# First attention: maxima of up to 1024 columns in two slots of two banks, scores in three single banks, value products in halves, another chunk order

### What is the reference?

```python
x = L0_attn_x                                   # (1, 2048, 256)
x = x + 0.5 * _L0_ffn_ref(_layernorm(x), ...)
x = x + _L0_attn_ref(_layernorm(x), Wq, bq, Wk, bk, Wv, bv, Wo, bo)
x = x + 0.5 * _L0_ffn_ref(_layernorm(x), ...)
x = x + 0.5 * _L1_ffn_ref(_layernorm(x), ...)
x = x + _L1_attn_ref(_layernorm(x), ...)
x = x + 0.5 * _L1_ffn_ref(_layernorm(x), ...)

def _L0_attn_ref(...):                          # N_HEADS 16, N_KV_HEADS 2, D_HEAD 16
    scores = jnp.einsum('bqkgd,bskd->bkgqs', Qg, K) / sqrt(16)
    scores = jnp.where(causal, -jnp.inf, scores)
    attn = jax.nn.softmax(scores, axis=-1)
    out = jnp.einsum('bkgqs,bskd->bqkgd', attn, V).reshape(Bx, Tx, C)
    return out @ Wo + bo
```

### What does the change do?

The row maxima are taken over pieces of up to 1024 columns, in two slots of two banks each; where fewer than 513 columns are left, one instruction takes two heads, and under 257 four. The 640 instructions of before become 304. Scores go to three single banks in turn, and ScalarE takes a unit's four heads in three instructions. The diagonal of the second scores is no longer masked by products on TensorE: GpSimd sets it to zero in the exponentials. The value products of a unit are made in two halves of the query columns, with a score and a piece of maxima between them. The first four heads' chunks run in ascending order as before, then all others in descending order of length with the heads innermost. Rows are turned after 3 later pieces at the start (before, 4).

```diff
+SLOT0 = 2 * CHUNK
+def max_pieces(j, qt):
+    length = (qt + 1) * P
+    rest = length % SLOT0
+    heads = 4 if 0 < rest <= CHUNK // 2 else 2 if 0 < rest <= CHUNK else 1
+    return [(j, qt, h, 1, k0, SLOT0) for k0 in range(0, length - rest, SLOT0) for h in range(QUAD)] \
+        + [(j, qt, h, heads, length - rest, rest) for h in range(0, QUAD if rest else 0, heads)]
...
-    chunks = [(g, c) for g in range(QUADS) for c in (range(CHUNKS) if g + 1 < QUADS else range(CHUNKS)[::-1])]
+    chunks = [(0, c) for c in range(CHUNKS)] + [(g, c) for c in range(CHUNKS)[::-1] for g in range(1, QUADS)]
...
-    BANKS = 3
-    BEHIND = 4
+    BEHIND = 3
...
+    def groups(cls, u):
+        return {0: ((0, 2), (2, 1), (3, 1)), 1: ((0, 2), (2, 1), (3, 1)), 2: ((0, 1), (1, 2), (3, 1))}[u % cls.SCORES]
...
-        score_ps = m.ps("score_ps", [P, 2, 2, CHUNK])
-        ring_ps = m.ps("ring_ps", [P, BANKS, CHUNK])
+        score_ps = m.ps("score_ps", [P, SCORES, CHUNK])
+        ring_ps = m.ps("ring_ps", [P, SLOTS, 2, CHUNK])
...
+            for u, (j, kt) in enumerate(plan.units):
+                if plan.diagonal(u):
+                    off = (kt - CT * plan.chunks[j][1]) * P
+                    pool.wait_ge(exped, SCORES + (u + 1) * QUAD)
+                    block_of = prob[:, u % plan.RING, :, off:off + P]
+                    pool.affine_select(out=block_of, in_=block_of, compare_op=ALU.is_ge, fill=0.0, base=0,
+                                       pattern=[[0, QUAD], [1, P]], channel_multiplier=-1).then_inc(cut, 1)
...
-                dve.tensor_reduce(part[:, qt, h, kc:kc + 1], ring_ps[:, i % BANKS, 0:w], AX.X, ALU.max) \
-                   .then_inc(ring_used, 1)
+                to = part[:, qt, h:h + heads, k0 // SLOT]
+                tile = ring_ps[:, i % SLOTS, :, :]
...
+                dve.tensor_reduce(to, tile, AX.X, ALU.max).then_inc(ring_used, 1)
...
-                for pair in range(2):
-                    act.wait_ge(scored, u * 2 + pair + 1)
-                    act.activation(prob[:, u % plan.RING, 2 * pair:2 * pair + 2, off:CHUNK],
-                                   score_ps[:, pair, :, off:CHUNK], ACT.Exp, scale=SCALE).then_inc(exped, 1)
+                for h, heads in plan.groups(u):
+                    bank = (u * QUAD + h) % SCORES
+                    act.wait_ge(scored, u * QUAD + h + heads)
+                    act.activation(prob[:, u % plan.RING, h:h + heads, off:CHUNK],
+                                   score_ps[:, bank:bank + heads, off:CHUNK], ACT.Exp, scale=SCALE) \
+                       .then_inc(exped, heads)
...
+                for h in range(h0, h0 + heads):
+                    rows = slice(h % 2 * HALF, h % 2 * HALF + MAX0)
+                    bank = h % 2 if heads > 1 else 0
+                    first = h // 2 * w if heads == 4 else 0
+                    for at in range(0, w, CHUNK):
...
+                        ins = pe.matmul(slot[:, bank, first:first + to], qs[rows, 2 * g + h // 2, qt * P:(qt + 1) * P],
+                                        ks[rows, g // 2, k0 + at:k0 + at + to], start=True, stop=not last)
+                        if last:
+                            ins = masked(slot[:, bank, first + to - P:first + to], h % 2, MASK_QK)
+                        bank += 1
...
-                if diagonal:
-                    for h in range(2):
-                        ins = masked(score_ps[:, pair, h, off:off + P], h, MASK_KQ)
...
+                middle = (off + CHUNK) // 2
+                at = slice(off, middle) if half == 0 else slice(middle, CHUNK)
+                if half == 0:
+                    pe.wait_ge(exped, SCORES + (u + 1) * QUAD)
+                    if plan.diagonal(u):
+                        pe.wait_ge(cut, plan.diagonals_to(u))
...
                 if u < UNITS:
                     score(u, 0)
+                    score(u, 1)
                 for n in tiles[0:1]:
                     max_tile(n)
                 if u < UNITS:
-                    score(u, 1)
-                for n in tiles[1:3]:
+                    score(u, 2)
+                if plan.LAG <= u < plan.STEPS:
+                    weigh(u - plan.LAG, 0)
+                if u < UNITS:
+                    score(u, 3)
+                for n in tiles[1:2]:
                     max_tile(n)
                 if plan.LAG <= u < plan.STEPS:
-                    weigh(u - plan.LAG)
-                for n in tiles[3:]:
+                    weigh(u - plan.LAG, 1)
+                for n in tiles[2:]:
                     max_tile(n)
```

More of the change, by code:

```diff
@@ L678, in _, with diagonal, diagonals_to @@
                     ins.then_inc(v_done, 1)
+SLOT0 = 2 * CHUNK
[5 more added lines that the diff above has]
+        + [(j, qt, h, heads, length - rest, rest) for h in range(0, QUAD if rest else 0, heads)]
 class Attn0Plan:
-    chunks = [(g, c) for g in range(QUADS) for c in (range(CHUNKS) if g + 1 < QUADS else range(CHUNKS)[::-1])]
+    chunks = [(0, c) for c in range(CHUNKS)] + [(g, c) for c in range(CHUNKS)[::-1] for g in range(1, QUADS)]
     units = [(j, kt) for j, (g, c) in enumerate(chunks) for kt in range(CT * c + CT)]
-    tiles = [(j, CT * c + t, kc, h) for j, (g, c) in enumerate(chunks) for t in range(CT) for kc in range(c + 1)
-             for h in range(QUAD)]
+    SLOT, SLOTS = SLOT0, 2
+    SCORES = 3
+    tiles = [piece for j, (g, c) in enumerate(chunks) for t in range(CT) for piece in max_pieces(j, CT * c + t)]
+    MOST = -(-T // SLOT)
     LAG = 2
     RING = 4
-    BANKS = 3
-    BEHIND = 4
+    BEHIND = 3
     AHEAD = 4
     starts = [u for u, (j, kt) in enumerate(units) if kt == 0]
-    ends = [n + 1 for n, (j, qt, kc, h) in enumerate(tiles) if (qt % CT, kc, h) == (CT - 1, qt // CT, QUAD - 1)]
+    ends = [n + 1 for n, (one, after) in enumerate(zip(tiles, tiles[1:] + [(len(tiles),)])) if after[0] > one[0]]
     STEPS = len(units) + LAG
+    @classmethod
+    def groups(cls, u):
+        return {0: ((0, 2), (2, 1), (3, 1)), 1: ((0, 2), (2, 1), (3, 1)), 2: ((0, 1), (1, 2), (3, 1))}[u % cls.SCORES]
+    @classmethod
+    def diagonal(cls, u):
+        j, kt = cls.units[u]
+        return kt >= CT * cls.chunks[j][1]
+    @classmethod
+    def diagonals_to(cls, u):
+        return sum(cls.diagonal(v) for v in range(u + 1))
     @classmethod
@@ L753, in attn0 @@
     ring = plan.ring()
-    UNITS, BANKS = len(plan.units), plan.BANKS
-    LATE = next(n for n, (j, qt, kc, h) in enumerate(plan.tiles) if qt >= TILES // 2)
+    UNITS, SLOT, SLOTS, SCORES = len(plan.units), plan.SLOT, plan.SLOTS, plan.SCORES
+    LATE = next(n for n, (j, qt, h, heads, k0, w) in enumerate(plan.tiles) if qt >= TILES // 2)
     IDENT, MASK_QK, MASK_KQ = range(3)
@@ L758, in attn0 @@
         m = Core(nc, stack, "attn0_")
-        part = m.sb("part", [P, TILES, QUAD, CHUNKS])
+        part = m.sb("part", [P, TILES, QUAD, plan.MOST])
         mx = m.sb("mx", [P, P])
@@ L774, in attn0 @@
         exped = m.sem("exped")
+        cut = m.sem("cut")
         weighed = m.sem("weighed")
@@ L789, in _ @@
             for j, (g, c) in enumerate(plan.chunks):
-                sp.wait_ge(ring_used, BANKS + ring["rows", j] + 1)
+                sp.wait_ge(ring_used, SLOTS + ring["rows", j] + 1)
                 for h in range(QUAD):
@@ L799, in _ @@
         def _(dve):
-            dve.sem_inc(ring_used, BANKS)
+            dve.sem_inc(ring_used, SLOTS)
             dve.wait_ge(part_blank, 2)
             def reduce_max(n):
-                j, qt, kc, h = plan.tiles[n]
+                j, qt, h, heads, k0, w = plan.tiles[n]
                 c = plan.chunks[j][1]
-                w = min(CHUNK, (qt + 1) * P - kc * CHUNK)
                 i = ring["tile", n]
@@ L815, in reduce_max @@
                 dve.wait_ge(ring_done, i + 1)
-                dve.tensor_reduce(part[:, qt, h, kc:kc + 1], ring_ps[:, i % BANKS, 0:w], AX.X, ALU.max) \
-                   .then_inc(ring_used, 1)
+                to = part[:, qt, h:h + heads, k0 // SLOT]
+                tile = ring_ps[:, i % SLOTS, :, :]
+                if heads == 4:
+                    tile = tile[:, :, 0:2 * w].rearrange("p b (e w) -> p b e w", e=2)
+                    to = to.rearrange("p (e b) -> p b e", e=2)
+                elif heads == 2:
+                    tile = tile[:, :, 0:w]
+                else:
+                    tile = tile.rearrange("p b w -> p (b w)")[:, 0:w]
+                    to = to[:, 0:1]
+                dve.tensor_reduce(to, tile, AX.X, ALU.max).then_inc(ring_used, 1)
                 if n + 1 == plan.ends[j]:
@@ L820, in reduce_max @@
                         dve.wait_ge(ring_done, ring["rows", j - 1] + 1)
-                    dve.wait_ge(ring_used, BANKS + i + 1)
+                    dve.wait_ge(ring_used, SLOTS + i + 1)
                     dve.tensor_reduce(mx[:, 0:QUAD * CT].rearrange("p (h t) -> p t h", t=CT),
-                                      part[:, CT * c:CT * c + CT, :, 0:c + 1], AX.X, ALU.max, negate=True) \
```

(57 more changed lines are left out.)

### What did one profiled run look like?

How to read it: one execution, slowest core, us unless ns; L and a number is a source line. 1 busy time by engine, 2 the same in 40 slices (tenths; PEclk the granted TensorE clock), 3 DMA queues, 4 the chain that set the end, 5 groups by cost and what they waited for, 6 DMA issues and landing times. The chain is left out here.

```text
span 2264.4 us, 44662 instructions
## 1 busy us (share of the span) xinstructions
PE 1980.6 (87%) x17088; PEld 1213.7 (54%) x17088; DVE 1665.9 (74%) x3520; ACT 1139.1 (50%) x1674; POOL 983.9 (43%) x854
## 2 busy tenths in 40 slices
PE   4669999998559979995899999999999999979898
PEld 3323333333445544442566666666666666768555
DVE  6569889984775668885887888878788888612665
ACT  1415666687424422331566666666666666710332
POOL 0000000000204415662587888877788888810132
PEclk8758999999759989996999999999999999989899
DMA  1240000000220003455387686657776674262000
GB/s 50 51 66 1 2 1 2 1 1 9 69 94 1 1 19 112 121 157 139 57 113 76 76 113 76 76 76 108 76 76 75 80 76 57 48 232 85 1 19 19
DMA packets 207235, 142.33 MB, mean 63 GB/s; under 512 B 128428, under 2 KB 181052, under 8 KB 202176
## 3 DMA queue, kind: packets, MB, share of 16 engines
q1 hardware_dynamic: 202768, 137.58, 35.6%
q10 hardware_dynamic: 4272, 2.10, 0.4%
HBM read 76.06 MB, written 46.53 MB: 54 GB/s over the span
## 5 line engine op out<-in xcount | busy, mean ns | idle before, releaser
L1702 POOL TENSOR_TENSOR attn_low<-attn_prob,attn_high 128x1024 f16<-128x1024 f32 (+2 forms) x448 | 604.6, 1369 | 168.0 <-ACT attn_prob L1818 159.5
L1818 ACT ACTIVATE attn_high<-attn_shift 128x1024 f16<-128x1024 f32 (+2 forms) x448 | 320.9, 716 | 321.1 <-DVE attn_shift L1774 252.2
L1870 PE MATMUL attn_o_ps<-attn_v,attn_high 128*128 128x129 f16 x2176 | 390.7, 220 | 36.3 <-DVE attn_att L1745 25.5
L816 DVE TENSOR_REDUCE attn_part<-attn_ring_ps 128x1 f32<-128x512 f32 (+3 forms) x640 | 349.2, 603 | 70.0 <-PE attn_ring_ps L891 56.5
L1871 PE MATMUL attn_o_ps<-attn_v,attn_high 128*128 128x128 f16 x2176 | 391.0, 221 | 1.2 <-issue 1.1
L1872 PE MATMUL attn_o_ps<-attn_v,attn_low 128*128 128x129 f16 x2176 | 390.1, 219 | 0.0
L1731 DVE TENSOR_REDUCE attn_part<-attn_max_ps 128x1 f32<-128x512 f32 x384 | 262.0, 686 | 102.3 <-PE attn_max_ps L1835 90.1
L878 ACT ACTIVATE attn_prob<-attn_score_ps 128x1024 f32<-128x1024 f32 (+3 forms) x320 | 269.5, 897 | 127.9 <-PE attn_score_ps L936 70.1
L1774 DVE TENSOR_TENSOR attn_shift<-attn_score_ps,attn_row 128x1024 f32<-128x1024 f32 (+1 forms) x376 | 304.1, 823 | 23.5 <-PE attn_score_ps L1851 17.8
L1818 ACT ACTIVATE attn_prob<-attn_shift 128x1024 f32<-128x1024 f32 (+2 forms) x448 | 316.2, 706 | 0.0
L1835 PE MATMUL attn_max_ps<-attn_kk,attn_q 128*128 128x512 f16 (+3 forms) x640 | 226.6, 356 | 43.8 <-DMA attn_kk<-qk_scr 15.4
(11 more groups left out here) (214 smaller groups left out, 3204.3 us busy)
## 6 DMA issues: line engine op xcount, KB each, us to landing
qk_scr<-qkv_qk SPq DMA_DIRECT2D x80, 256.0 KB, 2.8
attT_scr<-attn_attT SPq DMA_DIRECT2D x64, 256.0 KB, 2.6
wo_attT<-attT_scr SPq DMA_DIRECT2D x16, 1024.0 KB, 8.1
attn_row<-row_scr SPq DMA_DIRECT2D x62, 256.0 KB, 3.7
attn_q<-qk_scr SPq DMA_DIRECT2D x14, 1024.0 KB, 14.9
v_scr<-qkv_v SPq DMA_DIRECT2D x16, 256.0 KB, 3.2
a_qs<-q_scr SPq DMA_DIRECT2D x12, 256.0 KB, 9.2
f_wqkv_raw<-in_wqkv SPq DMA_DIRECT2D x1, 3072.0 KB, 10.6
```

Source lines behind the costliest of these rows:

```text
L816: dve.tensor_reduce(part[:, qt, h, kc:kc + 1], ring_ps[:, i % BANKS, 0:w], AX.X, ALU.max) \
L1702: ins = pool.tensor_tensor(low[:, u % plan.RING, s, off:CHUNK], prob[:, u % 2, s, off:CHUNK], high[:, u % plan.RING, s, off:CHUNK], ALU.su ...
L1818: ins = act.activation(out, shift[:, u % 2, s, off:CHUNK], ACT.Exp, scale=SCALE)
L1870: pe.matmul(o_ps[:, t, 0:VO], ph, vh, start=start, stop=False, skip_group_check=True)
```

### How long did it take before?

| what | before |
| --- | --- |
| median of three runs | 2260.91 us |
| profiled execution | 2266.24 us, span 2264.4 us |
| busy over the span: PE, DVE, ACT, POOL | 1980.6, 1665.9, 1139.1, 983.9 us |
| busy from 152 to 563 us (411 us, the first attention): PE, DVE, ACT, POOL | 393.13, 342.97, 277.11, 0.00 us |
| granted TensorE clock in 152 to 563 us | 0.95 |
| busy from 540 to 563 us (23 us): PE, DVE, ACT | 19.50, 5.64, 16.61 us |

### Did it help?

Run time went up by 8.3%.

The changed kernel takes 2445.39 us (median of four runs, 2441.57 to 2460.13) where the kernel before takes 2262.16 us: a ratio of 1.0828, 95% interval 1.0771 to 1.0886, so it is 8% slower. The ratio is that of the fast runs alone, without one of 7442.99 us of the kernel before. The profiled execution spans 2442.4 us. The first attention, from just ahead of its first exponentials (156 us in both) to its end, lasted from about 152 to 563 us; now it lasts to 733 us. From there to the end both take much the same: 2264.4 - 563 = 1701 us before, 2442.4 - 733 = 1709 us after. The time went into the stage that was changed.

A forecast was written before the change was run, and what follows sets the result against it. The prediction took VectorE to pace most of the first attention, about 411 us: 17 us off units it paces, less 2 us net loss elsewhere, made 15 us off, 2246 us, range 2220 to 2270.

The forecast's parts named there:

- VectorE sets the pace: First attention, away from the diagonal: twelve maxima back to back in 7.54 us, so a unit of four takes at least 2.51 us.
- 33 us were to come off VectorE: First attention: 304 maxima instructions instead of 640, 336 fewer at 0.098 us each, take 33 us off VectorE.
- 98 ns of fixed cost a maximum: VectorE's maxima: of 628 ns each, 530 are columns at 1.035 ns a column and about 98 are fixed.
- 0.19 us off each of some 90 units: Units VectorE paces: two 1024-column maxima need about 2.32 us, 0.19 less; over about 90 units 17 us off.
- the lost pairing of scores: TensorE, first attention: the third and fourth score lose their partner in the other row half; no separate size given.
- The strongest way to the other side: TensorE limits full units at 2.66 us where 2.51 stood, 17 us more: 2278 us; no chance of its own given.
- Value products in halves: TensorE: two halves cost up to 0.22 us more per unit, some 20 us over 160 units if about half is hidden.
- The loss of the mask products: TensorE loses the scores' 512 mask products, 49.0 us of busy time that largely overlaps the rest.

### Why was the prediction wrong?

The forecast was 2246 us with a range of 2220 to 2270, and the kernel takes 2445.39 us. The main cause is TensorE's clock. Before, it was granted 0.95 of full speed over the stage; after, it was granted 0.50, 1.2 GHz, from 262 to 505 us with TensorE busy for all of those 243 us, so three of the four longest chunks took 80 to 81.5 us each, where such a chunk took 38.6 before. What this hangs on is the maximum over 1024 columns of one head: its two products lie in the same row half of the array and run one after another, on 48 of its 128 rows. With the same 1024 columns taken as 512 of two heads, in the two row halves, and all else kept, the clock was 0.98 in those chunks, they took 40 to 44 us and the kernel 2279.48 us. With the one-head maxima kept and a useless product on all 128 rows put before each, the clock was 1.00 in those chunks and the kernel got faster, 2408.13 us. There a long chunk took 57.1 us; an added product held the next back by 0.27 us, 8.6 us over the 32 of a chunk, so that without them it would take an estimated 48.5 us at full clock. Of the 40 us between 81.5 and the 41.4 us of two-head maxima, some 33 are then the clock and 7 the overlap that was lost. The four longest chunks together took 290.9 us with one-head maxima and 166.4 us with two-head ones, so 124 of the 166 us that the two-head maxima give back lie there.

The one-head maxima do not decide the clock alone. With them kept and the value products made whole again, one longest chunk ran at 1.00 in 50.1 us and the next at 0.50 in 76.1 us. That the clock falls for want of a partner in the other row half fits the runs, and none shows it by itself.

- VectorE sets the pace, and fewer, larger maxima relieve it: this held in direction, as the wait of TensorE's weight loads for VectorE fell from 139.1 to 7.1 us. The size was off: 33 us were to come off VectorE, and its maxima's busy time fell from 349.2 to 335.4 us, 13.8 us. The forecast took 98 ns of fixed cost a maximum from a row of twelve back to back. Five 1024-column maxima back to back took 5.74 us, 1.15 us each, as reckoned; but most of them now wait for their products, and all 160 over one head took 1224 ns in the mean.
- The sum took 0.19 us off each of some 90 units (a unit is one chunk by 128 keys), which needs TensorE to do a unit in about 2.3 us: this is the step that failed. The sum took every product at the full clock, as in the rows of before. It had the lost pairing of scores as a small remark and the lost pairing of the maxima not at all, and it had no term for the clock. In the slow stretch a unit took 5.22 us.
- The strongest way to the other side named TensorE as the new limit, split products and unpaired scores in strict order, at 2.66 us a unit and 2278 us. The engine was right, and what it lacked was the clock: at a granted 1.00 three shorter chunks of 12 units took 31.2 to 32.1 us, against 29.6 to 30.3 us with two-head maxima, 0.1 to 0.2 us a unit, near the 0.15 us of that rival.
- Value products in halves were to cost up to 0.22 us a unit. Their busy time came out so: 0.64 + 0.64 us in halves against 1.07 us whole, at full clock. But it was not lost time. With two-head maxima, the kernel with whole value products was slower, 2338.71 against 2279.48 us: with three score banks TensorE waits for ScalarE ahead of the fourth score, 83.1 us against 17.2, and the first half of the value products fills that gap. With one-head maxima the kernel with whole value products took 2401.82 us, with the low clock for a shorter time; so there the halves did cost, by way of the clock.
- The loss of the mask products and the other chunk order do not bring the low clock alone: both are in the kernel of 2279.48 us.

What sets the low clock off and ends it is not explained to the last step. Turning the kernel before to take its 512-column maxima head after head left clock and time as they were (0.94 over the stage, 2270.20 us); there many of the single products still started beside a score, which may be why. Nor was it tried what leaves the kernel with two-head maxima 0.7% behind the one before; its waits of scores for ScalarE, 117.2 us on the weight loads where the kernel before has 34.1, point to the three score banks.

### What carries over to other kernels?

Where products use only half of TensorE's rows, look at what runs beside each of them before you merge work for another engine: split a larger reduction so that its products fall into different row halves. When a matmul-heavy stage is reordered, check the granted clock by stretch first, since a busy share of 100% can be an engine at half speed. A term for the clock belongs in the forecast of any change to which products run side by side, above all where the kernel before already begins the stage at 1.2 GHz, as here (0.50 from 152 to 180 us).

### What did the runs show of the hardware?

TensorE was granted 1.2 GHz for 243 us while the profile counts it busy for all of them. The Trainium skill, "TensorE: Matmul & The Clock Gate", Part 1: The HAM clock gate, says that a monitor passes either half or all of the clock's pulses, by how busy the engine has lately been. The two levels agree with the 0.50 and 1.00 here; that half was granted through 243 us in which the profile counts the engine busy throughout does not fit busy time as the profile counts it. So the busy time of a profile does not tell which level is granted. The clock of the changed kernel fell and rose in the midst of work, with TensorE busy at least 93% of each stretch around (windows: the stretch and its length, then PE busy; the clock is third from the end):

```profile
255.00:260.00 5.00, 4.78 (x50) 1.59 (x43) 3.98 (x5) 3.18 (x6) 0.63 (x1) 1.00 0.01 3
260.00:265.00 5.00, 4.67 (x36) 1.56 (x36) 3.33 (x4) 3.88 (x6) 0.00 (x0) 0.65 0.00 2
265.00:270.00 5.00, 5.00 (x28) 2.17 (x30) 2.10 (x4) 1.65 (x3) 0.00 (x0) 0.50 0.00 0
```

```profile
512.00:516.00 4.00, 4.00 (x28) 1.01 (x20) 1.71 (x2) 1.13 (x3) 0.00 (x0) 0.50 0.00 0
516.00:520.00 4.00, 4.00 (x41) 1.17 (x36) 2.39 (x3) 2.66 (x5) 0.00 (x0) 0.82 0.02 4
520.00:524.00 4.00, 3.77 (x43) 1.03 (x37) 2.62 (x3) 3.41 (x5) 0.00 (x0) 1.00 0.00 0
```

It fell as the diagonal units of the third chunk gave way to the full units of the first of the longest chunks, and rose after the last of these had begun, when a unit had fewer pieces of maxima beside it: two before, and by the program's order 114 over 68 units after.

Two 512-column products on 48 rows took 0.38 us together in different row halves (two-head maxima) and 0.60 us in the same (one-head maxima, with the useless products), both at a granted 1.00. The same page of the Trainium skill, Part 3: Packing small matmuls, has it that products at different tile positions run at once; the trace agrees by this pair of numbers.

Work that nobody needs made a kernel faster, 2445 to 2408 us, with the clock over the long chunks at 1.00 where it had been 0.50 for most of them.
